# One PSUM bank moved from the first score pass to the second in a fused attention and expert kernel

### What does this kernel compute?

```python
x = L0_attn_x
h = _layernorm(x, axis=-1) * (1 + ca) + sa
x = x + ga * _L0_attn_ref(h, L0_attn_Wq, L0_attn_Wk, L0_attn_Wv, L0_attn_Wo)
...
scores = jnp.einsum('bhqd,bhkd->bhqk', q, k) / jnp.sqrt(jnp.asarray(dk, jnp.float32))
scores = jnp.where(causal_mask, -jnp.inf, scores)
weights = jax.nn.softmax(scores, axis=-1)
out = jnp.einsum('bhqk,bhkd->bhqd', weights, v)
...
h = _layernorm(x, axis=-1) * (1 + cb) + sb
x = x + gb * _L0_ffn_ref(h, L0_ffn_Wg, L0_ffn_bg, L0_ffn_W1, L0_ffn_W2, L0_ffn_W3)
```

### What was edited?

The second pass gets three banks in rotation, the first pass two. The bank of the second pass is now counted through all units, since 38 is no multiple of 3; the starting credit of exp_done and the count that the value products wait for are raised by one with it, so that these wait for the same exponential as before. The first pass takes its depth from NS in the code that stands.

```diff
-NS = 3
+NS, NB = 2, 3
...
-        psT = ctx.enter_context(nc.psum_tensor("psT", [P, 2, BANK], F32))
+        psT = ctx.enter_context(nc.psum_tensor("psT", [P, NB, BANK], F32))
...
-            act.sem_inc(exp_done, 2)
+            act.sem_inc(exp_done, NB)
...
-                nc.scalar.activation(prob[:, (u * UT + n) % NPROB, 0:w], psT[:, n % 2, 0:w], ACT.Exp,
+                nc.scalar.activation(prob[:, (u * UT + n) % NPROB, 0:w], psT[:, (u * UT + n) % NB, 0:w], ACT.Exp,
...
-                    out = psT[:, n % 2, w * m:w * (m + 1)]
+                    out = psT[:, (u * UT + n) % NB, w * m:w * (m + 1)]
...
-                pe.wait_ge(exp_done, u * UT + (end + 3))
+                pe.wait_ge(exp_done, u * UT + (end + 1 + NB))
```

### What does the profiler show before the change?

One profiled execution on the slowest core, in us unless ns is written; L12 is line 12 of the kernel. 1 busy time (PEld: TensorE's weight loads), 2 busy tenths in 40 slices (PEclk: granted clock), 3 DMA queues, 4 the chain that ended last, 5 costly groups with the idle time before them and its releaser, 6 DMA issues. The chain is left out here.

```text
span 1358.3 us, 20197 instructions
## 1 busy us (share of the span) xinstructions
PE 1125.4 (83%) x7596; PEld 715.6 (53%) x7596; DVE 760.0 (56%) x1655; ACT 602.7 (44%) x1163; POOL 362.5 (27%) x307
## 2 busy tenths in 40 slices
PE   5588898999889888988888889622988988988896
PEld 3243343435443435443435333411988888988896
DVE  4378777574686574677564763122644644644642
ACT  2205565554655463655553547112532532532531
POOL 3500033012234232224232205244032032132132
PEclk9688899988899898899889989755999999999998
DMA  9611113111224221213221202213152351451521
GB/s 288 209 58 36 54 54 115 58 49 35 82 70 137 77 74 39 80 46 121 90 67 41 84 27 62 82 34 112 45 152 37 116 152 16 137 152 26 158 40 20
DMA packets 83301, 113.10 MB, mean 83 GB/s; under 512 B 11770, under 2 KB 70277, under 8 KB 83205
## 3 DMA queue, kind: packets, MB, share of 16 engines
q1 hardware_dynamic: 69124, 83.33, 19.6%
q0 software_dynamic: 14080, 28.48, 8.3%
HBM read 77.51 MB, written 37.26 MB: 84 GB/s over the span
## 5 line engine op out<-in xcount | busy, mean ns | idle before, releaser
L786 DVE TENSOR_REDUCE mx<-psS 128x1 f32<-128x512 f32 (+3 forms) x608 | 382.3, 657 | 238.1 <-PE psS L1052 133.0
L667 ACT ACTIVATE ring<-psT 128x512 f32<-128x512 f32 (+1 forms) x608 | 336.9, 575 | 284.7 <-PE psT L1069 143.3
L1052 PE MATMUL psS<-stk 96*128 96x512 bf16 (+3 forms) x768 | 249.0, 348 | 46.7 <-DMA stk<-scr 36.6
L1069 PE MATMUL psT<-stk 98*128 98x512 bf16 (+3 forms) x768 | 247.7, 345 | 16.8 <-ACT ring L667 15.7
L1366 PE MATMUL psH<-dT,w_hi 128*128 128x320 f32 x1024 | 232.8, 312 | 16.4 <-DVE hm L1493 11.9
L1366 PEld LDWEIGHTS psH<-dT,w_hi 128*128 128x128 f32 x1024 | 173.7, 189 | 21.6 <-DVE hm L1493 15.5
L1069 PEld LDWEIGHTS psT<-stk 98*128 98x128 bf16 x768 | 75.2, 99 | 187.7 <-ACT ring L667 120.3
L1089 PE MATMUL psO<-ring,va 128*17 128x512 f32 (+3 forms) x1536 | 168.7, 514 | 0.3 <-ACT attnT L673 0.3
L1366 PE MATMUL psH<-dT,w_lo 128*128 128x320 f32 x512 | 158.7, 310 | 0.0
L1329 POOL DMA_INDIRECT out<-eo,place x40 | 62.4, 1561 | 291.8 <-DVEq L1481 285.4
L1052 PEld LDWEIGHTS psS<-stk 96*128 96x128 bf16 x768 | 78.9, 103 | 100.9 <-DMA stk<-scr 40.1
(11 more groups left out here) (154 smaller groups left out, 1357.6 us busy)
## 6 DMA issues: line engine op xcount, KB each, us to landing
ring<-in_w SPq DMA_DIRECT2D x48, 512.0 KB, 6.3
scr<-parts POOLq DMA_DIRECT2D x16, 768.0 KB, 6.3
stk<-scr SPq DMA_DIRECT2D x64, 192.0 KB
stk<-scr SPq DMA_DIRECT2D x64, 128.0 KB
rsum<-rsums_d SPq DMA_DIRECT2D x64, 128.0 KB, 2.8
disp<-attnT SPq DMA_DIRECT2D x8, 660.0 KB
dx<-disp SPq DMA_DIRECT2D x8, 660.0 KB, 5.5
x_rows<-in_x SPq DMA_DIRECT2D x4, 1024.0 KB, 8.9
```

Of the source, the lines that this page charges most:

```text
L667: nc.scalar.activation(prob[:, (u * UT + n) % NPROB, 0:w], psT[:, n % 2, 0:w], ACT.Exp, scale=DK ** -0.5).then_inc(exp_done, 1)
L786: v.tensor_reduce(mx[:, s, heads[0]:heads[0] + nh, i], psS[:, k % NS, 0:w * nh].rearrange("p (h w) -> p h w", h=nh), AX.X, ALU.max).then_i ...
L1052: ins = mm(out, stk[0:MROW, s, 0, h, P * i:P * (i + 1)], stk[0:MROW, s, 1, h, a:e], start=True, stop=not diag)
L1069: ins = mm(out, stk[:, s, 1, h, P * j:P * (j + 1)], stk[:, s, 0, h, a:e], start=True, stop=not diag)
```

### How fast was the old version?

| | |
|---|---|
| median of three runs | 1355.64 us (1349.81 to 1361.24) |
| the profiled execution | 1360.4 us, span 1358.3 us |
| TensorE busy with matmuls | 1125.4 us (83%) |
| VectorE busy | 760.0 us (56%) |
| ScalarE busy | 602.7 us (44%) |
| GpSimd busy | 362.5 us (27%) |
| mean granted TensorE clock | 0.915 |

### Faster or slower?

The kernel now needs 1.3% more time.

The changed kernel took 1369.24 us (median of six runs, 1366.65 to 1373.63) against 1352.72 us (six runs, 1343.63 to 1361.24), a ratio of 1.0127 with a 95% interval of 1.0076 to 1.0177. In a second comparison it took 1369.75 against 1354.72 us, a ratio of 1.0116 (1.0074 to 1.0158).

The account below looks back on a forecast made before the run. TensorE was taken to bound the attention part; 30 us of added waits for VectorE less 12 us gained before psT made 18 us on 1355.64, rounded down to 1370 us, range 1344 to 1398.

Parts of the forecast that it names:

- The main cause: Attention: TensorE issues in fixed order, so an unread bank stops everything behind it; two first-pass banks wait oftener for VectorE.
- The wait for VectorE: Before the first pass's psS: two to three times 15.7 us, about 35 to 40 in place of 7.4, 30 us more.
- The gain at the second pass: Before the second pass's psT: of TensorE's 15.7 us idle in 27 waits for ScalarE, 12 us counted as gained.
- the added side: First pass with two banks: the longer waits for VectorE before psS, put at 30 us more.
- The allowance for overlap: Whole sum: rounded down to 1370 us since part of the new waits takes the place of other waits.
- The place: Most new waits fall in units with rotary products or routing, where VectorE does several long operations between two maxima.
- The strongest way to the other side: Attention: VectorE's bursts fit two banks, its waits grow a few us, ScalarE waits and exposed loads vanish; about 1338 us.

### Why was the prediction right, and where two errors met?

The change gave the second pass of the scores (read by ScalarE) a third PSUM bank and took one of three from the first pass (read by VectorE). 1370 us were forecast and 1369.24 measured, against 1352.72 before. The direction and its cause were right; one term of the sum wasn't, and that the number came so close is in part luck.

**The main cause.** TensorE issues the tiles of both passes and the side work in one fixed order, and with two banks for the first pass it stops whenever VectorE is a tile and some side work behind. This wait alone, with three banks kept where they were and only the wait set one tile earlier, took the kernel from 1355.56 to 1373.81 us (1.0126, 1.0045 to 1.0207), which is the whole loss, at the same mean granted clock of 0.922. In its trace TensorE waited 30.3 us before the first pass for VectorE, against 9.3 us in the kernel before, both from 70 to 900 us.

**The wait for VectorE came out near its size.** Forecast were 35 to 40 us in place of 7.4; from 90 to 900 us it was 33.2, so 26 us more where 30 were put in. The size was a guess, two to three times ScalarE's wait behind two banks, and no working stood behind the factor. (VectorE's work in 50 us was read as 25 to 42 us; the row says 26. Nothing hangs on it.)

**The gain at the second pass was the step that failed.** 12 of the 15.7 us that TensorE waited for ScalarE were counted as gained. The wait did fall by 11.1 us, to 4.6. But the time did not follow: with all banks placed as the change has them, the second pass three deep took 1369.75 us and two deep 1369.65. TensorE's idle time over the attention loop was 91.5 us three deep and 87.8 two deep, in an earlier pair of traces 87.8 and 83.9. What TensorE saved before one pass it waited for elsewhere: in the later pair the wait for VectorE's maxima was longer by 3.7 us (35.3 against 31.6), that for the maxima it transposes by 3.5 (4.7 against 1.2), and smaller ones besides. The forecast made its allowance for waits that take each other's place only on the added side, and not for this term. One reserve stays: the runs three deep had the lower granted clock (0.919 against 0.925 in the mean), so a gain of a few us may be hidden behind it.

**The allowance for overlap was right in kind.** The forecast was rounded down, by 4 us, because new waits take the place of others. They did, and by more: TensorE's idle time over the loop rose from 81.6 us by 6.2 us in the first trace of the change and by 9.9 in the second, though the waits for VectorE in it rose by some 23 to 24, from 6.3 to 30.4 and 29.2. The shorter wait for ScalarE is not the reason: with the second pass two deep as well, the waits for VectorE in the loop were 18 to 20 us longer than before (23.9 and 25.8) and the idle time only 2.3 and 6.2. In the first trace of the change the wait for the loads from DRAM before the first pass fell from 36.6 to 32.9 us and that for the routing's label sums, 6.5 us before, was gone. So the sum came out by two errors that met, which is luck: no 12 us were gained in time, and the added waits cost less than their own 26.

**The place was right for the loop.** The forecast put most of the waits in units with rotary products or routing. In the first trace of the change, waits right behind VectorE's rotary operations come to 11.6 us (1.05, 1.30, 0.52 and 1.00 us, in each of three sequences) and those behind the routing's operations to 8.7 (the longest 2.49), so 20 of the 30.4 us of the loop. Not foreseen was the lead-in, where 36 tiles of the first pass run before the second pass begins: it took 31.1 us in place of 26.0, in all five traces with a two-deep first pass and full maxima it took 31.1 to 32.0. With the added idle time in the loop that makes 11 to 15 us in the two traces of the change, beside the 15 to 16.5 by which the medians differ. This is no full account: TensorE's busy time in the loop also differs between the traces (671.2 us before; 666.4 and 671.7 after, at a clock of 0.93, 0.94 and 0.93), and in one trace with both passes two deep the same sum gives only 7.4 us.

**The strongest way to the other side** was that VectorE's bursts are short enough for two banks, which would have given 1338 us. They weren't, by the 33.2 us above. When each maximum read half of its columns and took 407 ns in place of 657, TensorE still waited 18.1 us for VectorE in the changed kernel, but that lay only 1.4 us above the kernel before with the same shorter maxima (1330.45 and 1329.01 us).

The Trainium skill (Perfetto Trace Analysis, section Matmuls) says that independent groups of matmuls should rotate through different PSUM banks, so that emptying one overlaps the matmuls of the next. The traces agree, with 9.3 us of waits for VectorE at three banks and 30 to 36 at two. The same page of the Trainium skill, in its section Optimization Strategy, says that the same gap repeating for a stretch of the kernel can mean that PSUM has no room for the next tile. The wait of 1.30 us that comes back in three sequences fits that: it ends with the maximum that frees a bank.

### What carries over to other kernels?

Ask first which reader has the longest stretches of other work between two tiles, and do not simply take the bank from the reader behind which fewer waits are listed: here VectorE's list was the shorter one (7.4 us against 15.7) while it had the third bank, and grew to 33.2 without it. When one engine issues to two readers in a fixed order, do not count a shorter wait at one as gained before asking whether the other is waited for next; total idle time over the loop answers that, a single wait's row does not. Look at a pipeline's lead-in by itself: here only one of the two passes ran in it, and it alone took 5 us longer.

### What did the runs show of the hardware beyond that?

The shorter maxima took 26.6 us off the kernel before, in which TensorE had waited only 9.3 us for VectorE. In the profiled pair the lead-in was 3.2 us shorter (26.0 to 22.8) and the idle time in the loop 15.1 us (81.6 to 66.5), but TensorE's busy time in the loop was also 17.0 us shorter (671.2 to 654.2) for the same work; its granted clock there was 0.93 and 0.95. (What follows the loop was 7.2 us longer, 505.0 to 512.2.) The clock alone does not account for this: with both passes two deep and full maxima, the loop had the same clock of 0.95, to two places, and TensorE was busy 668.1 us in it, so 13.9 us more than with the shorter maxima. These two kernels issue the same matmuls and differ in how long a maximum takes and in the banks. That the records count time as busy for which a matmul is held back would fit; no run here shows it directly. The loop's row with the shorter maxima, to set beside those of the other kernels:

```profile
96.30:817.00 720.70, 654.21 (x4687) 308.15 (x4689) 360.14 (x1061) 414.12 (x776) 197.47 (x150) 0.95 0.22 71
```

Runs of one kernel differed with the granted clock by as much as the change did: of seven runs of the kernel before in one series, the shortest took 1347.24 us at a mean clock of 0.929 and the longest 1363.14 us at 0.919. The one pair of profiled runs of before and after, 6.3 us apart, would have undersized the change.
